# The call order of five engines in an mLSTM and feed-forward block: new lists for opening and step, own lists for the steps behind the loop

**Profiler page.** One profiled execution on the slowest core, in us unless ns is written; L12 is line 12 of the kernel. 1 busy time (PEld: TensorE's weight loads), 2 busy tenths in 40 slices (PEclk: granted clock), 3 DMA queues, 4 the chain that ended last, 5 costly groups with the idle time before them and its releaser, 6 DMA issues. The chain is left out here.

```text
span 635.9 us, 12210 instructions
## 1 busy us (share of the span) xinstructions
PE 556.9 (88%) x3280; PEld 355.7 (56%) x3332; DVE 491.1 (77%) x1366; ACT 484.1 (76%) x755; POOL 321.0 (50%) x515
## 2 busy tenths in 40 slices
PE   7885687969899989998989998999899999989995
PEld 7785555546546645565546645665556554455432
DVE  2156876876897788968898788968898789988872
ACT  3786788585979788895889687887889697786731
POOL 4067772534663666464573566374655566245200
PEclk9979897998999999999999999999999999999998
DMA  8869302620755246520854266522663044423324
GB/s 329 368 229 330 122 2 83 183 51 1 200 144 140 49 114 189 178 51 5 224 135 116 49 165 165 148 49 41 200 158 98 15 110 123 133 39 88 74 47 118
DMA packets 100768, 80.53 MB, mean 127 GB/s; under 512 B 69248, under 2 KB 85760, under 8 KB 98176
## 3 DMA queue, kind: packets, MB, share of 16 engines
q1 hardware_dynamic: 100160, 79.71, 43.7%
q10 hardware_dynamic: 576, 0.44, 0.3%
HBM read 54.84 MB, written 8.52 MB: 100 GB/s over the span
## 5 line engine op out<-in xcount | busy, mean ns | idle before, releaser
L675 PE MATMUL GU<-WQ,xqT 128*128 128x512 bf16 x988 | 234.0, 382 | 16.0 <-DVE FF L1481 10.5
L675 PEld LDWEIGHTS GU<-WQ,xqT 128*128 128x128 bf16 x1024 | 97.9, 98 | 128.1 <-DVE FF L1481 17.5
L690 PE MATMUL ACC<-WQ,FF 128*128 128x512 bf16 x496 | 115.7, 382 | 6.2 <-DMA FF<-FF 5.3
L1481 DVE TENSOR_TENSOR FF<-FF,GU 128x512 f32<-128x512 f32 x128 | 86.4, 681 | 16.4 <-ACT FF L1006 10.4
L1006 ACT ACTIVATE FF<-GU,cgu 128x512 f32<-128x512 f32 x128 | 86.4, 685 | 16.0 <-PE GU L675 15.6
L690 PEld LDWEIGHTS ACC<-WQ,FF 128*128 128x128 bf16 x512 | 50.0, 98 | 63.1 <-DMA FF<-FF 7.2
L1014 ACT ACTIVATE FF<-FF,hs 128x1024 int16<-128x1024 f32 x64 | 72.4, 1148 | 10.7 <-DVE hs L1512 8.3
L974 ACT ACTIVATE work<-AT,pb 128x128 f32<-128x128 f32 x128 | 48.1, 457 | 22.3 <-POOL pb L1853 22.3
L622 PE MATMUL AT<-vext,CT 128*128 128x129 f32 x256 | 50.3, 287 | 10.3 <-DVEq L1430 6.1
L1815 POOL TENSOR_TENSOR qw<-qT,bc 128x512 f32<-128x512 f32 x28 | 36.0, 1286 | 45.3 <-DMA bc<-gate_rows 44.9
L984 ACT ACTIVATE work<-work,magic,xs 128x512 f32<-128x512 f32 x32 | 26.0, 812 | 34.3 <-DVE xs L1467 34.2
(11 more groups left out here) (122 smaller groups left out, 1094.9 us busy)
## 6 DMA issues: line engine op xcount, KB each, us to landing
bc<-gate_rows SPq DMA_DIRECT2D x32, 512.0 KB, 4.6
xin<-in_x SPq DMA_DIRECT2D x32, 256.0 KB, 5.2
kT<-in_ctx_t SPq DMA_DIRECT2D x8, 1024.0 KB, 6.9
vext<-in_ctx SPq DMA_DIRECT2D x32, 256.0 KB, 5.4
out<-FF SPq DMA_DIRECT2D x32, 256.0 KB, 4.4
WQ<-in_w_gate SPq DMA_DIRECT2D x4, 1024.0 KB, 12.9
FF<-in_w_up SPq DMA_DIRECT2D x4, 1024.0 KB, 20.7
WQ<-in_w_down SPq DMA_DIRECT2D x2, 1024.0 KB, 11.3
```

Source lines behind the costliest of these rows:

```text
L675: last = nc.tensor.matmul(dst, xqT[:, b, P * k:P * (k + 1)], w[:, k, 512 * j:512 * (j + 1)], start=(k == 0), stop=(k == KC - 1))
L690: last = nc.tensor.matmul(ACC[:, :], hT[:, b % 2, P * k:P * (k + 1)], WD[:, 4 * place(2, k // 4) + k % 4, :], start=(k == 0), stop=(k == J ...
L1481: V.tensor_tensor(h[:, b % 2, 512 * j:512 * (j + 1)], sg[:, j % 2, :], GU[:, 2 * (j % 2) + 1, :], ALU.mult).then_inc(h_done, 1)
```

**Starting point.**

| what | before |
|---|---|
| median of 3 runs | 639.19 us (636.15 to 640.9) |
| span of the profiled execution | 635.9 us |
| PE busy | 556.9 us, 88% |
| DVE busy | 491.1 us, 77% |
| ACT busy | 484.1 us, 76% |
| POOL busy | 321.0 us, 50% |
| DMA, share of 16 engines | 43.7% in the main queue |

**Computes.**

```python
# x, ctx: (4, 1024, 512) f32; 4 heads of 128; INNER = 2048
def _mlstm_forward(q, k, v, ...):                    # q = layernorm(x), k = v = ctx
    igate = gate_input @ ig_kernel + ig_bias         # gate_input = concat(q, k, v)
    fgate = gate_input @ fg_kernel + fg_bias
    log_D = (cums_i - cums_j masked) + ig            # cums = cumsum(log_sigmoid(fg))
    D = jnp.exp(log_D - max_log_D)
    C = einsum('bnsd,bntd->bnst', qh, kh) / sqrt(DH) * D
    normalizer = maximum(abs(C.sum(-1)), exp(-max_log_D))
    h = einsum('bnst,bntd->bnsd', C / (normalizer + 1e-6), vh)
    return per_head_norm(h) * outnorm_weight

def _bitlinear(x, w):     # rows of x rounded to 8 bits, w to -1, 0, 1 times its mean magnitude
    return jnp.einsum('bsi,oi->bso', _act_quant(x), _weight_quant(w))

x = x + mlstm(layernorm(x), ctx, ctx, ...)
y = layernorm(x)
x = x + _bitlinear(silu(_bitlinear(y, w_gate)) * _bitlinear(y, w_up), w_down)
```

**Patch.** No call is changed in what it computes, and none is added or left out but for the counts of `keep_warm` in the opening and one wait in `result` for the last group. The lists of all five engines' queues (SyncE's DMA issues among them) stand in another order. The step of the loop is cut at another place: calls that closed a step before (TensorE's gate_up(now, 1, 0) to transpose_xq(now, 3), VectorE's h_scale(former, 2) to weigh(now, 3)) open the next one, and the tables that number the uses of the shared PSUM banks follow. Behind the loop each engine has a written list, `closing`, instead of three more steps of the loop's list. Shown are the tables, TensorE's lists, ScalarE's end, and parts of VectorE's.

```diff
@@ -60,23 +60,28 @@
 OPENING_TP = [
     ("q0", 0), ("q1", 0), ("q2", 0), ("q3", 0), ("gates", 0), ("rows", 0), ("q0", 1), ("xq0", 0),
     ("xq1", 0), ("q1", 1), ("q2", 1), ("xq2", 0), ("q3", 1), ("gates", 1), ("rows", 1), ("xq3", 0),
-    ("q0", 2), ("q1", 2), ("q2", 2), ("q3", 2), ("gates", 2), ("xq0", 1), ("rows", 2), ("xq1", 1),
-    ("xq2", 1), ("xq3", 1)
+    ("q0", 2), ("q1", 2), ("q2", 2), ("q3", 2), ("gates", 2), ("xq0", 1), ("rows", 2), ("xq1", 1)
+]
+TP_ORDER = [
+    ("xq2", -1), ("xq3", -1), ("q0", 1), ("q1", 1), ("q2", 1), ("q3", 1), ("gates", 1), ("xq0", 0),
+    ("rows", 1), ("xq1", 0)
+]
+CLOSING_TP = [
+    ("xq2", 6), ("xq3", 6), ("xq0", 7), ("xq1", 7), ("xq2", 7), ("xq3", 7)
 ]
 OPENING_AT = [
     ("scores0", 0), ("scores1", 0), ("scores2", 0), ("scores3", 0), ("num0", 0), ("state0", 0),
     ("num1", 0), ("state1", 0), ("num2", 0), ("state2", 0), ("num3", 0), ("scores0", 1),
     ("scores1", 1), ("scores2", 1), ("scores3", 1), ("state3", 0), ("scores0", 2), ("scores1", 2),
     ("num0", 1), ("state0", 1), ("scores2", 2), ("scores3", 2), ("num1", 1), ("state1", 1),
-    ("num2", 1), ("state2", 1), ("num3", 1), ("state3", 1)
-]
-TP_ORDER = [
-    ("q0", 1), ("q1", 1), ("q2", 1), ("q3", 1), ("gates", 1), ("xq0", 0), ("rows", 1), ("xq1", 0),
-    ("xq2", 0), ("xq3", 0)
+    ("num2", 1), ("state2", 1), ("num3", 1)
 ]
 AT_ORDER = [
-    ("scores0", 1), ("scores1", 1), ("num0", 0), ("scores2", 1), ("state0", 0), ("scores3", 1),
-    ("num1", 0), ("state1", 0), ("num2", 0), ("state2", 0), ("num3", 0), ("state3", 0)
+    ("state3", -1), ("scores0", 1), ("scores1", 1), ("num0", 0), ("scores2", 1), ("state0", 0),
+    ("scores3", 1), ("num1", 0), ("state1", 0), ("num2", 0), ("state2", 0), ("num3", 0)
+]
+CLOSING_AT = [
+    ("state3", 6), ("num0", 7), ("num1", 7), ("num2", 7), ("num3", 7)
 ]
 
 
...
     if isinstance(g, int) and (what, g) in OPENING_TP:
         return OPENING_TP.index((what, g)) + 1
+    if isinstance(g, int) and (what, g) in CLOSING_TP:
+        return len(OPENING_TP) + (FULL_END - FULL) * len(TP_ORDER) + CLOSING_TP.index((what, g)) + 1
     i = [name for name, _ in TP_ORDER].index(what)
     return len(OPENING_TP) + (g - TP_ORDER[i][1] - FULL) * len(TP_ORDER) + (i + 1)
 
...
             def iteration(it):
 
-                former, now, coming = it - 1, it, it + 1
+                oldest, former, now, coming = it - 2, it - 1, it, it + 1
+                gate_up(former, 1, 0)
+                gate_up(former, 1, 1)
+                state_step(former, 3)
+                down(oldest, 3)
+                transpose_xq(former, 2)
+                gate_up(former, 1, 2)
+                transpose_xq(former, 3)
                 gate_up(former, 1, 3)
                 transpose_xn(coming, 0)
                 gate_up(former, 2, 0)
@@ -713,23 +761,23 @@
                 transpose_xn(coming, 1)
                 gate_up(former, 2, 1)
                 score(coming, 1)
+                gate_up(former, 2, 2)
+                numerators(now, 0)
                 transpose_xn(coming, 2)
-                numerators(now, 0)
+                gate_up(former, 2, 3)
                 down(former, 0)
-                gate_up(former, 2, 2)
-                gate_up(former, 2, 3)
                 score(coming, 2)
+                transpose_xn(coming, 3)
+                state_step(now, 0)
                 gate_up(former, 3, 0)
-                state_step(now, 0)
-                transpose_xn(coming, 3)
                 score(coming, 3)
                 gate_up(former, 3, 1)
+                transpose_gates(coming)
                 numerators(now, 1)
-                transpose_gates(coming)
+                gate_up(former, 3, 2)
                 down(former, 1)
-                gate_up(former, 3, 2)
+                state_step(now, 1)
                 gate_up(former, 3, 3)
-                state_step(now, 1)
                 transpose_xq(now, 0)
                 numerators(now, 2)
                 gate_up(now, 0, 0)
@@ -741,62 +789,53 @@
                 gate_up(now, 0, 2)
                 transpose_xq(now, 1)
                 gate_up(now, 0, 3)
-                gate_up(now, 1, 0)
-                gate_up(now, 1, 1)
-                state_step(now, 3)
-                down(former, 3)
-                transpose_xq(now, 2)
-                gate_up(now, 1, 2)
-                transpose_xq(now, 3)
 
             def opening():
 
-                keep_warm(14)
+                keep_warm(18)
                 transpose_xn(0, 0)
-                keep_warm(10)
+                keep_warm(2)
                 transpose_xn(0, 1)
-                keep_warm(1)
                 score(0, 0)
-                keep_warm(1)
+                transpose_xn(0, 2)
                 score(0, 1)
-                transpose_xn(0, 2)
-                keep_warm(1)
+                keep_warm(2)
+                score(0, 2)
                 transpose_xn(0, 3)
-                score(0, 2)
-                keep_warm(2)
+                keep_warm(3)
                 score(0, 3)
+                keep_warm(5)
+                transpose_gates(0)
+                keep_warm(17)
+                weight_total(0)
                 keep_warm(9)
-                transpose_gates(0)
-                keep_warm(15)
-                weight_total(0)
-                keep_warm(3)
                 transpose_rows(0)
-                keep_warm(31)
+                keep_warm(25)
+                weight_total(1)
+                keep_warm(8)
                 numerators(0, 0)
                 transpose_xn(1, 0)
-                weight_total(1)
-                keep_warm(12)
+                keep_warm(17)
                 state_step(0, 0)
                 keep_warm(2)
                 numerators(0, 1)
-                keep_warm(17)
+                keep_warm(20)
                 state_step(0, 1)
-                keep_warm(3)
+                keep_warm(2)
+                numerators(0, 2)
+                keep_warm(7)
                 transpose_xq(0, 0)
-                keep_warm(7)
-                numerators(0, 2)
-                keep_warm(3)
+                keep_warm(6)
                 transpose_xq(0, 1)
-                keep_warm(8)
-                weight_total(2)
                 gate_up(0, 0, 0)
                 state_step(0, 2)
-                transpose_xn(1, 1)
+                weight_total(2)
                 numerators(0, 3)
                 gate_up(0, 0, 1)
...
+            def closing():
+
+                gate_up(6, 1, 0)
+                gate_up(6, 1, 1)
+                state_step(6, 3)
+                down(5, 3)
...
+                transpose_xq(7, 2)
+                gate_up(7, 1, 2)
+                gate_up(7, 1, 3)
+                gate_up(7, 2, 0)
+                gate_up(7, 2, 1)
+                gate_up(7, 2, 2)
+                transpose_xq(7, 3)
+                down(7, 0)
+                gate_up(7, 2, 3)
+                gate_up(7, 3, 0)
+                gate_up(7, 3, 1)
+                gate_up(7, 3, 2)
+                gate_up(7, 3, 3)
+                down(7, 1)
+                down(7, 2)
+                down(7, 3)
...
 
             pe.wait_ge(pool_const, 1)
             opening()
             with pe.Fori(FULL, FULL_END) as it:
                 iteration(it)
-            for it in range(FULL_END, NG + 2):
-                iteration(it)
+            closing()
...
+                silu(7, 3, 0)
+                silu(7, 3, 1)
+                round_h(7, 2, 0)
+                silu(7, 3, 2)
+                round_h(7, 2, 1)
+                silu(7, 3, 3)
+                round_h(7, 3, 0)
+                round_h(7, 3, 1)
...
                 if live(o_out_at):
                     dve.wait_ge(o_out[b % 2], o_out_at)
+                if step_of(g) == NG - 1:
+                    dve.wait_ge(dve_seq, count.n)
                 V.scalar_tensor_tensor(o[:, b % 2:b % 2 + 1, :], ACC1, dq[:, b % 2:b % 2 + 1],
                                        xin[:, bass.ds(slot, 1), b, :], ALU.mult, ALU.add).then_inc(o_done, 1)
 
...
                 slot_former = slot_of(former)
                 slot_coming = slot_of(coming)
+                h_scale(oldest, 2)
+                state_update(former, 0)
+                weigh(former, 3)
                 x_stats(coming, 0, slot_coming)
                 multiply(oldest, 3, 0)
                 sum_gates(now)
@@ -1573,11 +1726,11 @@
                 multiply(oldest, 3, 1)
                 forget_rows(now)
                 head_stats(former, 1)
+                convert_h(oldest, 2)
+                h_max(oldest, 3)
                 x1_scale(former, 0)
-                h_max(oldest, 3)
+                multiply(oldest, 3, 2)
                 result(oldest, 1, slot_oldest)
-                convert_h(oldest, 2)
-                multiply(oldest, 3, 2)
                 state_update(former, 1)
                 multiply(oldest, 3, 3)
                 h_scale(oldest, 3)
...
+                multiply(7, 2, 3)
```

(258 more changed lines are left out.)

553 lines of the change are left out of this document (297 added, 256 removed).

**Estimate beforehand.** It took TensorE to bound the kernel where the lists repeat. From 639.2 us it took 7 us for waits, added 2 us for returning waits and took 3 us for the opening: 631 us, 8 times in 10 between 619 and 643 us.

**Outcome.** Change in run time: +1.6%.

The new kernel takes 649.2 us (median of 4 runs, 647.6 to 653.8) against 639.7 us before (median of 4). The ratio is 1.016, with an interval of 1.012 to 1.020: slower.

What follows compares the result with a forecast made beforehand.

Steps and rivals of the forecast that it cites:

- The change removes no work, so it can win only TensorE's gaps.: Whole kernel: only TensorE's idle time is winnable, about 4.4 us in each 60, some 14 us between 90 and 180 us.
- 7 us won at the two dearest waits: TensorE's state_step waiting for ScalarE's head norm, gate_up for VectorE's product, 10.5 us each: a third of 21 us won.
- 2 us that come back: Some of the short waits won on TensorE return under other names, costing 2 us.
- The opening, 3 us to be won: Opening, with nearly as many unread matmuls: 3 us won out of 5.2 us idle in 90 to 120 us.
- The end, nothing to be won: Closing: gate_up ends 3.6 us earlier, but h_scale(7, 3) behind result(7, 1) keeps the last down near 629 us.
- The slower end that was named: One engine's new order holds up another by 1.8 us in five steps, nothing won: 648 us; over 1% slower 0.16.

**Why the prediction was wrong.**

**The main cause.** The new order of GpSimd's calls inside the loop, under the other engines' new lists, made the kernel slower. With GpSimd's loop list alone put back, and all other lists new, the kernel took 637.8 us instead of 649.2 us, ratio 0.995 to the kernel before. The path has three links. First, large GpSimd calls now run beside short VectorE instructions that lead to TensorE's next work: beside GpSimd's fade_state and weigh_keys VectorE's scan over the gate rows takes 1.08 instead of 0.47 us and the addition behind it 0.95 instead of 0.28 us, and beside a second weigh_q in a row a copy of four columns takes 1.23 instead of 0.16 us. Second, TensorE therefore has two gaps of 1.8 us in each step but the first, which has one, ahead of transpose_rows and of score, where it had many of 1.0 us and less. Third, its granted clock falls from 2.4 to 1.2 GHz for 3.4 us behind five of the nine such gaps. In all, the five steps from TensorE's first gate_up of group 1 to that of group 6 take 361.5 instead of 350.9 us, 10.6 of the 12.4 us by which the profiled executions differ.

The Trainium skill, page "SBUF — State Buffer", section "SBUF: two separate sides", says that VectorE and GpSimd share one pair of SBUF ports as an exclusive lock, which a VectorE instruction in a two-port mode, or with two SBUF inputs against a GpSimd one that reads SBUF, has to hold, and that the loser waits until the other's instruction is over. The trace agrees: the copy ended at 276.57 us, 0.03 us behind the end of the second weigh_q (273.59 + 2.95 us), the scan at 242.46 us, 0.27 us behind the end of fade_state (241.10 + 1.09 us), and the addition behind it at 243.45 us, 0.14 us behind the end of weigh_keys (242.16 + 1.15 us). Each of these rests is shorter than the instruction takes alone. The ports themselves no run here shows.

**How much each link cost.** The five steps of the loop lost 10.6 us. With the two long gaps of each step filled by matmuls whose result nothing reads, the clock stayed at full and the five steps took 5.0 us less, 356.5 instead of 361.5 us. So about 5 us were the clock, and 5.6 us the rest, most of it the waits: those of the five steps come to 30.1 us, 4.5 more than the 25.6 us before. The new kernel's own steps agree. The stretch from transpose_rows to the next gap ahead of score, in a step with a fall of the clock and in one without:

```profile
246.20:283.90 37.70, 36.89 (x211) 22.54 (x211) 33.52 (x93) 30.91 (x46) 18.84 (x30) 0.95 0.54 146
391.60:428.50 36.90, 35.44 (x211) 21.32 (x211) 33.74 (x93) 30.70 (x46) 18.83 (x30) 1.00 0.54 150
```

It takes 0.8 us more with 3.4 us at half clock than without. The other stretch, from score(coming, 2) to the next transpose_rows, took 33.8 us with a fall (357.82 to 391.58 us) and 32.5 us without (285.76 to 318.22 us), 1.3 us more. Three falls of the first kind and two of the second make about 5 us, the same as the filled gaps gave back.

**The two gaps have separate causes, and the clock ties them together.** With only the second weigh_q moved back in GpSimd's list, the gap ahead of score fell from 1.8 to 0.8 us, that ahead of transpose_rows stayed at 1.8 us, and the loop got 3.5 us shorter. With only one fade_state and one weigh_keys moved back it was the other way round, and 5.1 us shorter. GpSimd's whole old list gave 11.5 us, which is 2.9 us more than the two taken singly: with either gap left the clock still fell in the loop, with neither it never did. That this is what the 2.9 us are is not shown, since the whole list moves other calls too and the three calls were not put back together.

**"The change removes no work, so it can win only TensorE's gaps."** This is the step that failed. It took every duration as fixed, and looked only at which call stands behind which on TensorE. But some short VectorE instructions on the way to TensorE's calls came to last two to eight times as long, and opened two gaps of 1.8 us in each step. VectorE's whole 26 us more for the same 1366 instructions overstate this: with GpSimd's old loop list 16.7 of them were still there, and the loss was not. It also had no term for the clock in the loop, though the kernel before ran the loop at full clock, with no gap over 1.0 us between its second and sixth step, and so could only lose there.

**"7 us won at the two dearest waits, 2 us that come back."** This term was mis-sized too. State_step's wait for the head norm and gate_up's wait for VectorE's product were 10.5 us each over the whole kernel, but only 2.7 and 4.3 us of them lay in the five steps; 11.5 us of the two lay ahead of them, in the opening. In the five steps gate_up's wait fell to 2.1 us, state_step's rose to 7.3 us, transpose_rows' wait for ScalarE rose from 1.4 to 7.2 us, and score's for the head norm from nothing to 9.2 us, in place of 4.8 us for another call of ScalarE. All waits together rose there from 25.6 to 30.1 us. The order was misread in places as well: down(former, 0) stands behind two more gate_up calls, not one, and copy_scores(coming, 1) and convert_h(former, 1) stand later, not earlier. No figure of the sum rests on that.

**The opening, 3 us to be won.** Not borne out in the profile: TensorE reached the second group's first gate_up at 164.7 instead of 163.3 us. Up to there the granted clock was 0.90 on average, against 0.94 before. This term can't be judged to a microsecond, as runs with the very same opening list for TensorE reached that point between 160.4 us (clock 0.93) and 165.7 us (0.90). With the old order in the loop and the new opening and closing kept, the kernel took 636.2 us, ratio 0.992, so opening and closing together are no part of the loss.

**The end, nothing to be won.** Right in its mechanism: with one down moved behind the last gate_up, gate_up ends earlier, but the last down does not start earlier for it. The last down started 13.8 us behind the end of gate_up (625.65 to 639.45 us) instead of 10.3 us, which is 3.5 us more and so nearly the 3.6 us of the down that had moved, since VectorE's h_scale(7, 3) waited for result(7, 1). Two things were missed: the wait of 5.7 us ahead of that down cost it the clock (5.51 instead of 3.63 us), and TensorE had lost 12.0 us by the start of group 6, so it started at 639 and not at 629 us (the closing had won 4.9 us by the end of gate_up, and 1.4 us were left of that at the last down).

**The slower end that was named,** one engine holding up another once in each step by 1.8 us, 648 us in all, came close to the time of 649.2 us. The size of the new gaps was indeed 1.8 us. But there are two in nearly each step, they replace shorter ones, and half of their price is the clock. The engine that held up another was GpSimd, by its large calls beside VectorE's short ones; with VectorE's own new order left, result and h_scale in it, the loss was gone. So the nearness of the time is in part luck.

**Two rival causes fell.** That opening and closing carry the loss: with the loop's old order between them the kernel was at 0.992 of the kernel before. That TensorE's numerators now stand too close ahead of score: with the second weigh_q alone moved back in GpSimd's list the gap ahead of score fell to 0.8 us, and with GpSimd's whole old list the loss was gone, TensorE's list being new in both. Putting TensorE's loop list alone back did not test this, as it took 719.3 us for another reason: ScalarE's new list has silu(former, 2, 2) ahead of abs_sums(now, 0), and sat idle for 6.5 us until the moved gate_up came. What stays open is where the 0.8% come from by which the old loop between the new ends beats the kernel before.

**What to carry to other kernels.**

When calls are put in another order, compare the busy time of each engine at the same count of instructions: 26 us more on VectorE for the same 1366 instructions were the sign here that it now ran beside GpSimd's large calls. Most of it cost nothing, so look then for the grown instructions that another engine's wait leads back to. Keep large GpSimd calls away from the short VectorE instructions that a TensorE call waits for: one such call put back made the loop 3.5 us shorter, two others 5.1 us, of 10.6 us lost. Before a wait is taken for winnable, look in which stretch it lies: of 21 us at the two dearest waits only 7.0 were in the five steps. Spread TensorE's waits rather than gather them, since nearly the same sum in longer gaps came with the lower clock here (25.6 us of waits in five steps and no fall; 27.3 us, with a gap of 1.8 us in each step, and falls), and put a list back one engine at a time to find a culprit, knowing that two engines' lists may only work as a pair.

**What the runs showed of the hardware.**

The granted clock fell to half behind gaps of only 1.8 us in an otherwise busy TensorE, though not behind each: of nine such gaps in the five steps of the new kernel five were followed by a fall within 2.2 us. With GpSimd's old list in the loop, each step had one gap of 1.3 us and two of 0.8 us, and the clock never fell in it. A stretch of 3.4 us at half clock cost 0.8 us in one part of the step and 1.3 us in another, and one of 6.8 us 2.7 us; all are less than half of their length. And a VectorE copy of 128 by 4 elements took 1.23 us beside a GpSimd call, nine times the 0.14 us of the shortest one.
